# GpSimd takes over part of a weight split, and four blocks of matmuls move behind fifteen others

## The chip, the cores and the metric

The kernel runs on one core of one Trainium2 chip. The metric is the device time of one execution in microseconds, the median of several runs. The engines are named as the profile names them: PE is TensorE (PEld its weight loads), DVE is VectorE, ACT is ScalarE, POOL is GpSimd, SP is SyncE.

## The reference

Three layers run one after the other on x of 8 x 64 rows with 512 columns: a slot attention over a context of 8 x 1601 rows with a GRU step (three iterations), a 16-head self-attention, and a mixture of experts. Only the last one and the end of the second matter here. The mixture, cut to its core:

```python
def _expert(xf, w1, w3, w2):
    return jax.nn.silu(xf @ w1) * (xf @ w3) @ w2
logits = xf @ router_w + router_b
topk_vals, topk_idx = jax.lax.top_k(logits, 2)
gates = jax.nn.softmax(sparse, axis=-1)              # two experts of eight for each row
routed = jax.vmap(_expert, in_axes=(None, 0, 0, 0))(xf, routed_w1, routed_w3, routed_w2)
routed_out = jnp.einsum('etd,te->td', routed, gates)
shared_out = jax.vmap(_expert, in_axes=(None, 0, 0, 0))(xf, shared_w1, shared_w3, shared_w2).sum(axis=0)
return (routed_out + shared_out).reshape(B, S, D)
```

There are 512 rows, 8 routed experts and 2 shared ones. An expert has w1 and w3 of 512 x 256 and w2 of 256 x 512.

## The kernel before

All matrix products of the mixture are made of three fp16 passes: a number is written as a high and a low fp16 half, and high x high, high x low and low x high are summed. So every fp32 weight has to be split. The weights of an expert are six chunks of 128 x 512 numbers (`CHUNKS = 6`). The split of a chunk is a scaled copy to fp16 (high) and then scale x weight minus high (low).

The program is a row of stages. A stage is a block in which each engine has its own list of instructions; all engines start the next stage together, when the last of them has ended the one before. The stages that matter are `head_attention` (heads, the self-attention) and then `experts`.

In heads SP loads the weights of the first five routed experts (`EARLY = 5`) into `wall`, and GpSimd does one memset. The shared experts' weights were loaded earlier. PE, ACT and DVE pass eight groups of heads through scores, softmax and values.

In experts the work comes as 8 shared blocks (two shared experts, four tiles of 128 rows each; `NSB = 8`) and then 15 routed blocks (`NB = 15`). A routed block is 128 rows of one expert, gathered from all rows. Every engine walks over the blocks in the same order, with index b. PE does for block b: `up(b)` (12 matmuls of 512 columns), then `turn(b - 1)` (two transposes), then `down(b - 2)` (6 matmuls). ACT does `tanh_of(b)`, `turned_high(b - 1)` and for a routed block `y_out`, which copies the result out of PSUM and stores it in DRAM. DVE does `gated(b)`, `turned_low(b - 1)`, and for the second shared expert `shared_sum`. After each of the blocks 0 to 7, ACT (`wall_high`) and DVE (`wall_low`) split six chunks of the 48 of the routed weights. DVE's chunk n waits for ACT's chunk n, and ACT's chunk n waits for DVE's chunk n - 2, since `wall` is split in place: the high half of chunk n lies on the end of the fp32 numbers of chunk n - 2. The shared weights are split by one large instruction on ACT (`shared_high`, L1641) and one on DVE (`shared_low`, L1701) for each shared expert.

The places of the routed rows are worked out by DVE: `choose` (L1744 to L1750) picks the two experts of each row, and at b = 2 `find_places` (L1767 to L1784) makes `where_i` and releases `placed`. GpSimd waits for it and scatters the rows to DRAM with 8 indirect DMAs (L1626). SP then brings each routed block back with a transposing DMA (L1604) into one of four buffers. PE's first routed `up` waits for the whole split and for its rows. After the last store GpSimd gathers the results with 8 indirect DMAs (L1634), DVE adds them to the sum (L1809, L1810), and SP writes the output.

Of the kernel before, what the change touches and what calls it, by code (L numbers as in the profile page):

```python
# [49 lines left out]
EARLY = 5  # L50
ROOM = 10 * GB * 64 + DC * D
# [1195 lines left out]
def head_attention(nc, c, dram, slots, rows, folded, woT, big, e_all):  # L1247
# [3 lines left out]
    with ExitStack() as ctx:  # L1251
# [43 lines left out]
        @block.gpsimd  # L1295
        def _(pool):
            pool.memset(prob, 0.0).then_inc(zeroed, 1)

# [211 lines left out]

def raw_of(wall, n):

    return wall[:, 2 * CHUNKS * n + 3:2 * CHUNKS * (n + 1) + 3].rearrange("p s d -> p (s d)").bitcast(F32)


def experts(nc, c, dram, rows, out, e):
# [4 lines left out]
    with ExitStack() as ctx:  # L1521
# [3 lines left out]
        def sem(name):  # L1525
# [7 lines left out]
        ws = e.room[:, 0:NS * CHUNKS * D].bitcast(F16).rearrange("p (n i c d) -> p n i c d", n=NS, i=2, c=CHUNKS)  # L1533
# [4 lines left out]
        shared_raw = e.raw  # L1538
        got = in_1[:, 0:2 * RT * D].rearrange("p (j t d) -> p j t d", j=2, t=RT)
        ysb = in_1[:, 2 * RT * D:3 * RT * D].rearrange("p (b d) -> p b d", b=RT)  # L1540
# [4 lines left out]
        gs = in_1[:, 3 * RT * D:].bitcast(F16).rearrange("p (b i h r) -> p b i h r", b=2, i=2, h=HH)  # L1545
        spare = e.room[:, NS * CHUNKS * D:]
# [20 lines left out]
            placed, owned, scattered, ws_hi, ws_lo, wall_hi, wall_lo, hid_done, tanhd, g_done, g_turned, gs_hi, gs_lo, \  # L1567
            down_done, shared_out, y_copied, summed, o_out, dve_done = (sem(n) for n in (
                "x_ready", "x_turned", "x_out", "x_hi", "x_lo", "r_in", "x16_hi", "x16_lo", "routed", "consts", "picked", "counted",
                "gexp_in", "gexp_out", "gates_out", "placed", "owned", "scattered", "ws_hi", "ws_lo", "wall_hi", "wall_lo",  # L1570
# [7 lines left out]
        NALL = NSB + NB  # L1578
        NW = NE * CHUNKS

        def wall_raw(n):
            return wall[:, 2 * n + 3:2 * n + 5].rearrange("p s d -> p (s d)").bitcast(F32)
# [4 lines left out]

        def chunks_in(b):

            return (min(CHUNKS * b, NW), min(CHUNKS * (b + 1), NW))  # L1590

# [3 lines left out]
        def _(sp):  # L1595
# [5 lines left out]
            for k in range(NB):  # L1601
                if k >= 4:
                    sp.wait_ge(hid_done, NSB + k - 3)
# [7 lines left out]
        def _(pool):  # L1611
# [18 lines left out]
            pool.wait_ge(ws_lo, NS)  # L1630
            pool.wait_ge(ws_hi, NS)
# [6 lines left out]
        def _(act):  # L1638
            def shared_high(s):
                act.wait_ge(e.shared_in[s], 48)  # L1640
                act.activation(ws[:, s, 0].rearrange("p c d -> p (c d)"), shared_raw[s], ACT.Copy, scale=WS).then_inc(ws_hi, 1)  # L1641
# [352 lines left out]
```

## Time and profile before

| | us |
|---|---|
| median of 3 runs | 975.69 (975.63 to 976.13) |
| the profiled execution, its time | 976.91 |
| its span, first to last instruction | 975.2 |
| heads, from and to | 734.99 to 813.96 |
| experts, from and to | 813.96 to 975.2 |
| experts: PE's first routed block starts | 886.03 |
| experts: the last `up` ends | 948.55 |

The span is what the profile's clock shows from the first to the last instruction; the profiled execution took 1.7 us more than its span, and 1.2 us more than the median run. Places in the rows are microseconds from the start of the span.

### The profile page before, as it was taken

The page shows a single profiled execution, that of the slowest core. Times are in us where ns is not written, and L with a number is a line of the kernel's source. Part 1 is how long each engine was busy: PE and PEld are TensorE (multiplying, and loading weights), DVE is VectorE, ACT ScalarE, POOL GpSimd, SP SyncE. Part 2 cuts the span into 40 slices and gives each one's busy share as a digit, 9 for nine tenths or more (in the row PEclk, how much of TensorE's full clock was granted, in tenths as well). Part 3 has the DMA queues.
Part 4 walks back from the last instruction along what each step waited for, and adds up shares of the span by engine and source line. Part 5 has one row for each costly group of instructions (what it writes and reads, how often), then busy time and mean ns, then how long its engine had stood idle before and what let it go on. Part 6 is the DMA issues. An engine that isn't in the chain of part 4 may idle for free. (4 is left out here: it accounts for less than half of the span.)

```text
span 975.2 us, 37746 instructions
## 1 busy us (share of the span) xinstructions
PE 789.1 (81%) x17278; PEld 657.8 (67%) x17278; DVE 594.9 (61%) x1109; ACT 366.1 (38%) x714; POOL 145.8 (15%) x390
## 2 busy tenths in 40 slices
PE   3697789989889979889989797956797866786991
PEld 1445689889889979789979797856456644333440
DVE  2777456866776947857857746353425765895222
ACT  3676415324424315434335212011235523573330
POOL 3020111211313021304113111010000000130003
PEclk9799789999999999999999999987796985887996
DMA  9867970372380480843451806033349305041435
GB/s 343 320 131 133 242 144 5 52 148 96 64 228 5 68 224 4 139 154 53 58 186 31 197 4 132 5 114 103 121 87 300 100 20 180 18 130 33 128 89 161
DMA packets 178953, 115.74 MB, mean 119 GB/s; under 512 B 145196, under 2 KB 157540, under 8 KB 175596
## 3 DMA queue, kind: packets, MB, share of 16 engines
q1 hardware_dynamic: 166048, 100.45, 41.2%
q10 hardware_dynamic: 11004, 7.61, 2.6%
q0 software_dynamic: 1744, 5.27, 1.9%
q8 instruction: 136, 2.23, 0.9%
q14 instruction: 21, 0.17, 0.1%
HBM read 61.94 MB, written 12.85 MB: 77 GB/s over the span
## 5 line engine op out<-in xcount | busy, mean ns | idle before, releaser
L987 PE MATMUL score<-qa,ctxT 128*128 128x64 f16 x3744 | 122.6, 196 | 19.3 <-issue 11.6
L987 PEld LDWEIGHTS score<-qa,ctxT 128*128 128x128 f16 x3744 | 118.7, 100 | 21.7 <-issue 13.0
L1006 PE MATMUL score<-qa,unit 128*128 128x64 f16 (+1 forms) x2496 | 122.8, 197 | 9.9 <-issue 8.2
L1006 PEld LDWEIGHTS score<-qa,unit 128*128 128x128 f16 (+1 forms) x2496 | 121.4, 101 | 11.5 <-issue 11.3
L1006 PE MATMUL score<-scratch,unit 128*128 128x64 f16 (+1 forms) x1248 | 121.1, 197 | 3.1 <-issue 3.1
L938 PEld LDWEIGHTS gate<-hs,whhT 128*128 128x128 f16 x3456 | 112.3, 100 | 16.7 <-issue 10.7
L938 PE MATMUL gate<-hs,whhT 128*128 128x64 f16 x3456 | 114.6, 196 | 9.7 <-issue 9.2
L1006 PEld LDWEIGHTS score<-scratch,unit 128*128 128x128 f16 (+1 forms) x1248 | 114.9, 101 | 2.8 <-issue 2.8
L938 PE MATMUL gate<-qa,Bt 128*128 128x64 f16 x3456 | 105.2, 193 | 3.2 <-DVE qa L761 2.8
L938 PEld LDWEIGHTS gate<-qa,Bt 128*128 128x128 f16 x3456 | 102.6, 98 | 3.6 <-DVE qa L761 3.0
L516 ACT ACTIVATE unit<-unit,rrow 128x512 f16<-128x512 f32 x96 | 65.4, 716 | 34.3 <-POOL rrow L95 18.9
L683 DVE SCALAR_TENSOR_TENSOR unit<-unit,rrow 128x512 f16<-128x512 f32 x96 | 68.8, 753 | 14.4 <-ACT unit L516 12.7
L540 ACT ACTIVATE scratch<-scratch 128x832 f32<-128x832 f32 x24 | 21.5, 897 | 136.3 <-DVE scratch L723 136.3
L86 POOL TENSOR_TENSOR scratch<-scratch 128x64 f32<-128x64 f32 x24 | 12.3, 512 | 365.1 <-DVE scratch L81 365.1
L507 ACT ACTIVATE unit<-unit 128x512 bf16<-128x512 f32 x96 | 59.3, 620 | 17.8 <-DMA unit<-in_ctx_dram 17.8
L1843 PE MATMUL e_hid<-wall,unit 128*128 x180 | 43.6, 394 | 8.8 <-DVE wall L1707 8.8
L548 ACT ACTIVATE scratch<-gate 128x512 f32<-128x512 f32 x24 | 14.2, 593 | 96.3 <-PE gate L938 96.3
L722 DVE TENSOR_REDUCE scratch<-score 128x13 f32<-128x832 f32 x24 | 24.6, 1023 | 39.5 <-PE score L987 39.5
L938 PE MATMUL score<-hs,A 128*128 128x64 f16 x1152 | 40.3, 197 | 3.9 <-issue 3.9
L938 PEld LDWEIGHTS score<-hs,A 128*128 128x128 f16 x1152 | 39.0, 102 | 4.1 <-issue 4.1
L1843 PEld LDWEIGHTS e_hid<-wall,unit 128*128 128x128 f16 x180 | 18.2, 101 | 31.8 <-issue 11.9
L1712 DVE SCALAR_TENSOR_TENSOR ctxT<-ctxT,e_hid 128x256 f32<-128x256 f32 x23 | 9.6, 419 | 47.4 <-ACT ctxT L1655 47.4
(254 smaller groups left out, 1343.7 us busy)
## 6 DMA issues: line engine op xcount, KB each, us to landing
unit<-in_ctx_dram SPq DMA_DIRECT2D x23, 1024.0 KB, 9.8
wall<-in_L_ffn_routed_w_dram SPq DMA_DIRECT2D x24, 512.0 KB, 8.7
xg_scratch<-wall SPq DMA_DIRECT2D x1, 3840.0 KB, 15.0
y_scratch<-ctxT ACTq DMA_DIRECT2D x15, 256.0 KB, 2.0
ctxT<-in_L_xattn_gru_wih_dram SPq DMA_DIRECT2D x3, 1024.0 KB, 17.5
ctxT<-in_L_xattn_gru_whh_dram SPq DMA_DIRECT2D x1, 3072.0 KB, 26.0
ctxT<-in_L_attn_Wqkv_dram SPq DMA_DIRECT2D x12, 256.0 KB, 8.3
ctxT<-in_L_ffn_shared_w_dram SPq DMA_DIRECT2D x6, 512.0 KB, 6.2
```

The costliest lines, as they stand in the source:

```text
L86: st.after(st(pool.tensor_tensor(t, y, y, ALU.mult)))
L507: act.activation(unit[b % 3][:, t % 2].bitcast(BF16), raw_tile(b, t), ACT.Square, accum_out=ssq[:, t:t + 1]).then_inc(squares, 1)
L516: act.activation(high_half(b, t), raw_tile(b, t), ACT.Copy, scale=rrow[:, t:t + 1]).then_inc(tile_high, 1)
L540: act.activation(e32[n], e32[n], ACT.Exp, scale=SLOT_SCALE).then_inc(expd[n], 1)
L548: act.activation(rz[n], gate[n][:, 0, :], ACT.Tanh, scale=0.5 / WS).then_inc(rz_tanh[n], 1)
L683: dve.scalar_tensor_tensor(low_half(b, t), raw_tile(b, t), rrow[:, t:t + 1], high_half(b, t), ALU.mult, ALU.subtract).then_inc(tile_low, 1)
L722: st.after(st(dve.tensor_reduce(rowmax[n], s, AX, ALU.max)))
L938: mm = pe.matmul(dst[o], a, b, start=start, stop=True, skip_group_check=True)
L987: mm = pe.matmul(score[n][:, t * K:(t + 1) * K], a, q, start=(k == 0), stop=(k == 3 * DC - 1), skip_group_check=True)
L1006: mm = pe.matmul(score[n][:, dc * K:(dc + 1) * K], a, q, start=first, stop=True, skip_group_check=True)
L1712: st.after(st(dve.scalar_tensor_tensor(t, t, 1.0, hid[:, b % 2, 0:HH * P], ALU.add, ALU.mult)))
L1843: mm = pe.matmul(hid[:, b % 2], a, w, start=(n == 0), stop=(n == 3 * DC - 1))
```

## The change

Four things change. (1) GpSimd splits all 12 chunks of the shared experts and the first 26 of the 48 routed chunks (`BY_POOL = 26`), one chunk at a time with three instructions: a multiplication in place, a copy to fp16, a subtraction. The 12 shared chunks and 14 routed ones (`IN_HEADS = 14`) stand in the stage heads, 12 routed ones in the stage experts, behind GpSimd's small constants and ahead of its scatter. (2) ACT and DVE lose `shared_high` and `shared_low`; they split the other 22 routed chunks behind blocks 0 to 3, 5 or 6 at a time. (3) The order of blocks is now the 4 of the first shared expert, the 15 routed ones, and the 4 of the second shared expert (`LATE = 4`, `FIRST = 4`). The first shared expert's sums are now drained by DVE for themselves, 4 more `shared_sum`. (4) `got` and `ysb` move from ctxT to `room`, where the split shared weights no longer stand: those are split in place.

```diff
+BY_POOL = 26
+IN_HEADS = 14
@@ head_attention, GpSimd
             pool.memset(prob, 0.0).then_inc(zeroed, 1)
+            for n in range(NS * CHUNKS):
+                if n % CHUNKS == 0:
+                    pool.wait_ge(e_all.shared_in[n // CHUNKS], 48)
+                if n >= 2:
+                    pool.wait_ge(e_all.shared_split, n - 1)
+                split_on(pool, e_all, "shared", n, n, e_all.shared_split)
+            routed_on(pool, e_all, 0, IN_HEADS)
@@ new functions
+def split_on(pool, e, kind, n, count, done):
+
+    raw, high, low = halves_of(e, kind, n)
+    pool.tensor_scalar(raw, raw, WS, None, ALU.mult).then_inc(e.scaled, 1)
+    pool.wait_ge(e.scaled, count + 1)
+    pool.tensor_copy(high, raw).then_inc(e.high_made, 1)
+    pool.wait_ge(e.high_made, count + 1)
+    pool.tensor_tensor(low, raw, high, ALU.subtract).then_inc(done, 1)
+
+
+def routed_on(pool, e, first, end):
+
+    for n in range(first, end):
+        if n % CHUNKS == 0:
+            pool.wait_ge(e.wall_in[n // CHUNKS], 48)
+        if n >= 2:
+            pool.wait_ge(e.routed_split, n - 1)
+        split_on(pool, e, "routed", n, NS * CHUNKS + n, e.routed_split)
@@ experts
+        LATE = 4
+        FIRST = NSB - LATE
         def chunks_in(b):
 
-            return (min(CHUNKS * b, NW), min(CHUNKS * (b + 1), NW))
+            n = NW - BY_POOL
+            return (BY_POOL + n * b // FIRST, BY_POOL + n * (b + 1) // FIRST) if b < FIRST else (NW, NW)
+
+        def what(b):
+
+            if FIRST <= b < FIRST + NB:
+                return b - FIRST, None, None
+            return (-1, *divmod(b if b < FIRST else b - NB, RT))
@@ experts, GpSimd
+            routed_on(pool, e, IN_HEADS, BY_POOL)
             pool.wait_ge(e.zeroed, 16)
             pool.wait_ge(x16_hi, 1)
@@ experts, ACT
             def wall_high(first, end):
                 for n in range(first, end):
-                    if n % CHUNKS == 0:
+                    if n % CHUNKS == 0 or n == BY_POOL:
                         act.wait_ge(wall_in[n // CHUNKS], 48)
-                    if n >= 2:
-                        act.wait_ge(wall_lo, n - 1)
-                    act.activation(wall[:, 2 * n], wall_raw(n), ACT.Copy, scale=WS).then_inc(wall_hi, 1)
+                    if n < BY_POOL + 2:
+                        act.wait_ge(e.routed_split, n - 1)
+                    else:
+                        act.wait_ge(wall_lo, n - 1 - BY_POOL)
+                    raw, high, low = halves_of(e, "routed", n)
+                    act.activation(high, raw, ACT.Copy, scale=WS).then_inc(wall_hi, 1)
-            shared_high(0)
@@
-                if b == 1:
-                    shared_high(1)
-                if b >= NSB + 2:
-                    y_out(b - NSB - 2)
+                if FIRST <= b - 2 < FIRST + NB:
+                    y_out(b - FIRST - 2)
@@ experts, DVE
-            shared_low(0)
@@
-                    shared_low(1)
```

On GpSimd, from the memset of heads on to the gathers. Before:

```order
L1297 MEMSET ctxT 128x2048
L1251 UNCONDITIONAL_BRANCH
L1610 UNCONDITIONAL_BRANCH
L1613 MEMSET e_rank 128x1 x8
L1615 MEMSET e_block_no 128x1 x15
L1617 MEMSET e_sums 128x16 x2
L1618 AFFINE_SELECT room<-ones 128x128
L1626 DMA xg_scratch<-ctxT,e_where_i 1920x1024 x8
```

In the changed kernel the same stretch (the three rows of a chunk stand 26 times in heads, the last of them first below, and 12 times in experts):

```order
L1538 TENSOR_TENSOR wall<-wall 128x512
L1253 UNCONDITIONAL_BRANCH
L1659 UNCONDITIONAL_BRANCH
L1662 MEMSET e_rank 128x1 x8
L1664 MEMSET e_block_no 128x1 x15
L1666 MEMSET e_sums 128x16 x2
L1667 AFFINE_SELECT room<-ones 128x128
L1534 TENSOR_SCALAR wall<-wall 128x512
L1536 CAST wall<-wall 128x512
L1538 TENSOR_TENSOR wall<-wall 128x512
...
L1676 DMA xg_scratch<-ctxT,e_where_i 1920x1024 x8
```

The scatter stood directly behind the constants and now stands behind 36 instructions more.

On ACT, the start of experts (`ctxT<-e_hid` is `tanh_of`, `e_gTb` is `turned_high`, `wall<-wall` is `wall_high`). Before:

```order
L1641 ACTIVATE room<-ctxT 128x3072
L1676 COPY ctxT<-e_y 128x4x128 x4
L1678 CAST unit<-ctxT 128x2048
L1680 CAST ctxT<-ctxT 128x4x512
L1655 ACTIVATE ctxT<-e_hid 128x256
L1649 ACTIVATE wall<-wall 128x512 x6
L1641 ACTIVATE room<-ctxT 128x3072
L1655 ACTIVATE ctxT<-e_hid 128x256
L1661 CAST ctxT<-e_gTb 128x256
```

And in the changed kernel:

```order
L1720 COPY ctxT<-e_y 128x4x128 x4
L1722 CAST unit<-ctxT 128x2048
L1724 CAST ctxT<-ctxT 128x4x512
L1702 ACTIVATE ctxT<-e_hid 128x256
L1696 ACTIVATE wall<-wall 128x512 x5
L1702 ACTIVATE ctxT<-e_hid 128x256
L1708 CAST room<-e_gTb 128x256
L1696 ACTIVATE wall<-wall 128x512 x6
```

The two large activations are gone, and the first five chunks of ACT are now chunks 26 to 30, which wait for GpSimd's chunks 24 and 25.

On PE, the end of experts, from the last routed `up` on. Before, the `up`, then `turn` and `down` of what is left:

```order
L1843 MATMUL e_hid<-wall,unit 128x512 x2
L1852 MATMUL e_gTb<-ident,unit 128x128 x2
L1869 ISA
L1869 MATMUL e_y<-wall,ctxT 128x512
L1869 ISA
L1869 MATMUL e_y<-wall,ctxT 128x512 x2
```

In the changed kernel, the shared blocks at the end (`e_hid<-ctxT` is an `up` of the second shared expert):

```order
L1880 MATMUL e_hid<-ctxT,unit 128x512 x12
L1889 MATMUL e_gTb<-ident,unit 128x128 x2
L1908 MATMUL e_y<-ctxT,room 128x512 x6
L1880 MATMUL e_hid<-ctxT,unit 128x512 x12
L1889 MATMUL e_gTb<-ident,unit 128x128 x2
L1908 MATMUL e_y<-ctxT,room 128x512 x6
L1889 MATMUL e_gTb<-ident,unit 128x128 x2
L1908 MATMUL e_y<-ctxT,room 128x512 x12
```

The `down` of the last routed block now stands behind the `up` of two shared blocks, where before it stood behind none.

## Rows read from the trace of the kernel before

**Rows 1.** Busy us of PE, PEld, DVE, ACT, POOL in experts, up to the routed blocks.
```profile
834.05:886.03 51.98, 33.63 (x148) 15.66 (x146) 46.94 (x96) 34.32 (x64) 12.14 (x8) 0.85 0.22 61
```

**Rows 2.** The chain that ended last, around the first routed block: start, us, what.
```profile
884.38 1.30 DVE wall L1707 x2
...
886.03 5.04 PE e_hid L1843 x12
...
892.58 2.59 PE e_hid L1843 x12
...
896.69 2.59 PE e_hid L1843 x12
```

**Rows 3.** GpSimd in order of time, heads and experts: start, us, line, operation.
```profile
734.99 1.80 POOL L1297 MEMSET ctxT<- 128x2048 f32 x1 [59.38 <-POOLq L1098]
814.82 0.29 POOL L1618 TENSOR_SCALAR_AFFINE_SELECT room<-ones 128x128 f32<-128x128 f32 x1
850.05 4.24 POOL L1626 DMA_INDIRECT xg_scratch<-ctxT,e_where_i  x1 [34.93 <-DVE e_where_i L1779]
...
863.24 1.08 POOL L1626 DMA_INDIRECT xg_scratch<-ctxT,e_where_i  x1 [0.30 <-issue]
957.17 1.00 POOL L1634 DMA_INDIRECT ctxT<-y_scratch,e_where_i  x1 [92.85 <-DMA y_scratch<-ctxT]
```

**Rows 4.** GpSimd's arithmetic, memset and cast where DVE does not hold it up.
```profile
3.46 0.51 POOL L416 MEMSET tail<- 128x512 f32 x1
8.37 0.20 POOL L429 CAST pick<-ident 128x8 f16<-128x8 f32 x1
640.08 0.32 POOL L89 TENSOR_TENSOR scratch<-scratch 128x64 f32<-128x64 f32 x1
640.48 0.37 POOL L90 TENSOR_SCALAR scratch<-scratch 128x64 f32<-128x64 f32 x1
...
642.11 0.24 POOL L94 TENSOR_SCALAR scratch<-scratch 128x64 f32<-128x64 f32 x1
```

**Rows 5.** DVE and GpSimd in order of time, where both are busy.
```profile
253.99 4.53 DVE L683 SCALAR_TENSOR_TENSOR unit<-unit,rrow 128x512 f16<-128x512 f32 x6
254.15 0.73 POOL L86 TENSOR_TENSOR scratch<-scratch 128x64 f32<-128x64 f32 x1 [7.87 <-DVE scratch L81]
...
258.14 0.55 POOL L91 TENSOR_TENSOR scratch<-scratch 128x64 f32<-128x64 f32 x1
```

**Rows 6.** Groups of DVE in heads: busy us, mean ns, idle before.
```profile
L1393 DVE TENSOR_TENSOR ctxT<-room,t_stat 64x512 f32<-64x512 f32 x16 | 11.0, 686 | 0.5
L1406 DVE TENSOR_TENSOR ctxT<-unit,ctxT 128x512 f16<-128x512 f32 x4 | 2.8, 692 | 11.2 <-ACT ctxT L1338 11.2
L1373 DVE TENSOR_TENSOR unit<-unit,wall 128x512 f32<-128x512 f32 x4 | 2.5, 683 | 0.0
```

**Rows 7.** DVE and ACT in order of time in experts, up to the scatter.
```profile
831.85 2.29 DVE L1792 TENSOR_TENSOR ctxT<-ctxT 128x2048 f16<-128x2048 f32 x1
834.84 4.06 DVE L1707 SCALAR_TENSOR_TENSOR wall<-wall 128x512 f16<-128x512 f32 x6
...
838.08 2.75 ACT L1641 ACTIVATE room<-ctxT 128x3072 f16<-128x3072 f32 x1
...
848.96 0.17 DVE L1779 CAST e_where_i<-e_where 128x8 int32<-128x8 f32 x1
...
849.95 3.35 DVE L1701 SCALAR_TENSOR_TENSOR room<-ctxT,room 128x3072 f16<-128x3072 f32 x1
```

**Rows 8.** SP's transposing loads in order of time, and their median time to landing.
```profile
866.08 68.02 SPq L1604 DMA_TRANSPOSE unit<-xg_scratch  x15
...
unit<-xg_scratch SPq DMA_TRANSPOSE x15, 3.4
```

**Rows 9.** The chain that ended last, from the last result to its store.
```profile
953.65 0.60 ACT ctxT L1669
954.28 2.01 DMA y_scratch<-ctxT
```

More of the change, by code:

```diff
@@ L1508, in load_expert, with halves_of @@
                   weights[2][ex].rearrange("(c p) n -> p c n", p=P)).then_inc(landed, 16)
+def halves_of(e, kind, n):
+    if kind == "routed":
+        span, high, low = e.wall[:], 2 * n, 2 * n + 3
+        raw = span[:, low:low + 2]
+    else:
+        span, high, low = e.free[1].bitcast(F16).rearrange("p (s d) -> p s d", d=D), max(2 * n - 1, 0), 2 * n + 2
+        raw = span[:, low:low + 2]
+    return raw.rearrange("p s d -> p (s d)").bitcast(F32), span[:, high], span[:, low]
+def split_on(pool, e, kind, n, count, done):
[12 more added lines that the diff above has]
+        split_on(pool, e, "routed", n, NS * CHUNKS + n, e.routed_split)
 def raw_of(wall, n):
@@ L1586, in wall_half, with shared_half @@
             return span[:, bass.ds(reg, 1), 2 * chunk].rearrange("p a d -> p (a d)")
+        def shared_half(s, i, chunk):
+            return halves_of(e, "shared", CHUNKS * s + chunk)[1 + i]
         def chunks_in(b):
-            return (min(CHUNKS * b, NW), min(CHUNKS * (b + 1), NW))
+            n = NW - BY_POOL
[4 more added lines that the diff above has]
+            return (-1, *divmod(b if b < FIRST else b - NB, RT))
+        drained = [(0, t) for t in range(RT) if RT + t >= FIRST] + [(1, t) for t in range(RT)]
         block = ctx.enter_context(nc.Block())
@@ L1721, in turned_low, with shared_sum @@
                     .then_inc(gs_lo, 1)
-            def shared_sum(t):
-                dve.wait_ge(down_done, RT * (NS - 1) + t + 1)
+            def shared_sum(t, b):
+                dve.wait_ge(down_done, b + 1)
                 dve.scalar_tensor_tensor(rows[:, t], yb[:, t], 1.0 / (WS * GS), rows[:, t], ALU.mult, ALU.add).then_inc(shared_out, 1)
@@ L1802, in _ @@
                     turned_low(b - 1)
-                if RT * (NS - 1) + 2 <= b < RT * NS + 2:
-                    shared_sum(b - 2 - RT * (NS - 1))
+                if b >= 2 and what(b - 2)[0] < 0 and what(b - 2)[1:] in drained:
+                    shared_sum(what(b - 2)[2], b - 2)
                 wall_low(*chunks_in(b))
@@ L1857, in down @@
                 pe.wait_ge(gs_lo, b + 1)
-                k, (s, t) = b - NSB, divmod(b, RT)
+                k, s, t = what(b)
                 if 0 <= k < RT:
-                    pe.wait_ge(shared_out, k + 1)
+                    pe.wait_ge(shared_out, 1 + max(i for i, d in enumerate(drained) if d[1] == k and RT * d[0] + k < FIRST))
+                if k < 0 and b >= FIRST:
+                    pe.wait_ge(y_copied, 1 + max(i for i in range(NB) if i % RT == t))
                 if k >= RT:
@@ L1906, in _ @@
                     down(b - 2)
-                if b >= NSB - 2:
-                    know(b - NSB + 2)
+                if b >= FIRST - 2:
+                    know(b - FIRST + 2)
 class Named:
@@ L1946, in perceiver_kernel @@
         e.free = (words(big.ctxT[0]), words(big.ctxT[1]), in_last[:, RT * D:])
-        e.raw = [e.free[1][:, n * CHUNKS * D:(n + 1) * CHUNKS * D] for n in range(NS)]
+        e.raw = [e.free[1][:, (n * CHUNKS + 1) * D:((n + 1) * CHUNKS + 1) * D] for n in range(NS)]
         e.xg_d = nc.dram_tensor("xg_scratch", [NB * P, 2 * D], F16)
@@ L1958, in perceiver_kernel @@
         e.wall_in = [sem(f"wall_in{n}") for n in range(NE)]
+        e.scaled, e.high_made = sem("scaled"), sem("high_made")
+        e.shared_split, e.routed_split = sem("shared_split"), sem("routed_split")
         big.v_moved = sem("v_moved")
```

56 lines of the change are left out of this document (22 added, 34 removed).

## The prediction

> **What bounds the kernel now.** I read the windows of experts first. Between its first block and its first routed block DVE is busy 46.94 of 51.98 us, PE only 33.63 [rows 1]. The chain of waits says the same: the last two instructions of the weight split on DVE end at 885.68, and PE starts the routed blocks at 886.03 [rows 2]. From there PE is the bound: a block every 4.11 us (892.58 to 896.69) after a first one whose `up` takes 5.04 instead of 2.59 us, at the lower clock, since PE had idled [rows 2]. Behind the last `up` (948.55) comes a serial tail: the result is copied from 953.65 for 0.60 us, stored in 2.01 us [rows 9], and the gathers begin at 957.17 [rows 3]. So two things may be gained: the split may end earlier, and the tail may be covered by PE work. Third I read GpSimd: it does one memset in heads, is free from 736.79 to 813.96, and free again from 815.11 to the scatter at 850.05 [rows 3].
>
> **Part 1, the price of a chunk on GpSimd.** No row has these shapes, so I scale. An instruction of 8 columns takes 0.20 us, which I take as fixed. The product of two tensors takes 0.32 at 64 columns, so 0.20 + 8 x 0.12 = 1.16 at 512. A scalar instruction with two operations takes 0.24, so 0.20 + 8 x 0.04 = 0.52; the memset of 512 columns takes 0.51, which fits. The scalar instruction with one operation takes 0.37, so 0.20 + 8 x 0.17 = 1.56 [rows 4]. The subtraction is of the first kind. The copy to fp16 has a row only at 8 columns; its ends are 0.51 (the memset) and 1.56 (the slowest of one input). The multiplication has one operation, as L90's addition, but its operation is the one that the fast instruction begins with. I take 0.52 for both and keep 1.56 as a rival. Each instruction waits for the one before on a semaphore; the starts of L89 and L90 are 0.40 apart with 0.32 of work [rows 4], so 0.08 a step, 0.25 a chunk. A chunk: 0.52 + 0.52 + 1.16 + 0.25, so 2.45; with some allowance for the fp16 side 2.55.
>
> The Trainium skill, GPSIMD Engine Reference, section Engine selection, calls one-input work on GpSimd roughly line rate, without naming a slow form; L90's 0.37 against L94's 0.24 speaks against it. By the page a chunk would have my price, by L90 it would have 3.6.
>
> **Part 2, what a busy DVE adds.** Six GpSimd instructions that start while DVE works through six two-input instructions last from 254.15 to 258.69, 4.54 us [rows 5]. Undisturbed, at the 0.24 to 0.37 of their kinds in rows 4, they would take about 1.9 of work and 0.4 of steps: 2.3. So DVE's 4.53 us cost GpSimd 2.2: half of DVE's two-input time. The other end is all of it, since GpSimd's 0.73 for an instruction of about 0.3 ends just behind the DVE instruction that it met. I take three quarters.
>
> **Part 3, heads.** 26 chunks: 66.3 us. DVE has 24 two-input instructions there, 11.0 + 2.8 + 2.5 = 16.3 us [rows 6]; half to all of it is 8.2 to 16.3. From 736.79 GpSimd ends at 811 to 819 against 813.96 now. In the other direction: a DVE instruction that meets a GpSimd one waits for what is left of it. If it does at all, that is (0.52² + 0.52² + 1.16²)/(2 x 2.55) = 0.37 us for each of 24, 9 us, of which the loop over groups of heads passes most to the end of the stage. No row has a GpSimd instruction long enough to show it, so the ends are 0 and 9. All engines wait for the last one at the end of heads: I take +4, the stage ends at 818.
>
> **Part 4, up to the scatter.** GpSimd's constants take 1.15 us (to 815.11 [rows 3]), then 12 chunks take 30.6, and DVE's two-input work beside them is two of 2.29 us [rows 7] and some 18 small ones of about 0.17, as the cast in the same rows, 7.7 in all, of which three quarters are 5.8. GpSimd ends at 818 + 1.15 + 30.6 + 5.8 = 855.5. Now the wait that the change adds: ACT's first two chunks, 26 and 27, wait for GpSimd's chunks 24 and 25, its last two. They stand behind block 0's `tanh_of`, at about 834; queued behind them on ACT are block 1's `tanh_of`, and so DVE's block 1, six more chunks and `find_places`. Before, DVE's first chunk (834.84) to the end of L1779 (849.13) took 14.3 us, in which ACT's `shared_high` of 2.75 held up block 1 [rows 7]. Without it, with one chunk fewer (0.68) and ACT's own 0.6 ahead, placing ends 11.6 us behind GpSimd's last chunk: at 867.1. GpSimd starts the scatter 0.92 later, as now (849.13 to 850.05). The scatter takes 14.27 us now (850.05 to 864.32); its first DMA takes 4.24 where the last takes 1.08, and it lies under L1701, which ends at 853.30 [rows 3, 7]. L1701 is gone, so I take off 3.2: 11.1. The first transposing load starts 1.76 later (864.32 to 866.08) and lands after 3.4 [rows 8]. In sum 17.2 behind placing: the routed blocks start at 884.3, against 886.03. The split of ACT and DVE ends earlier (6 + 5 + 6 chunks behind placing's start, about 23 us behind GpSimd's last chunk, 878.8) and hides. So the gain at the routed blocks is 1.7 us, though the two engines have 26 + 12 chunks less to do.
>
> **Part 5, the tail.** The 15 routed blocks take 62.5 us as before (886.03 to 948.55); PE idles ahead of them in both. Before, the last `down` ended 5.1 us behind the last routed `up`. Now it stands behind two more `up`s: 3 x (4.11 - 2.59) for turns and downs plus 2 x 2.59 = 9.7. Copy, store and the start of the gathers follow as before (3.5 us), so the gathers start 13.2 instead of 8.6 us behind the last routed `up`: a loss of 4.6. The four shared blocks on PE take 16.4 and end 21.5 behind it; from the first gather to the end of the span it is 18.0 us now (957.17 to 975.2), so the gathers' own chain ends 31.2 behind it, and those blocks are hidden. Losing them from ahead of the routed blocks gains nothing more, as the scatter is late there. The four more `shared_sum` of 0.6 us fall where DVE waits.
>
> **Sum.** 886.03 becomes 884.3, -1.7; the tail +4.6; together +2.9 on the span of 975.2. The profiled execution took 976.91, the median run 975.69; I add to the median: 978.6.
>
> **The rivals.**
>
> (A) The sum above, by its own ends from 974 to 984. Chance 0.35.
>
> (B) GpSimd and DVE hardly meet. Each GpSimd instruction leaves steps between, and DVE's small ones slip in. Then heads ends as now, GpSimd's last chunk at 815.1 + 30.6 = 845.7, placing at 857.3, routed blocks at 874.5: -11.5 + 4.6 = -6.9, so 968.8, own range 966 to 973. It decides for faster when the last chunk ends before about 851. For it: half the price of rows 5 in heads fits into the free 77 us. Against: 16 of DVE's 24 in heads come in pairs of one line, so the second meets a GpSimd instruction that waited. Chance 0.28.
>
> (C) The one-operation multiplication is slow as L90: a chunk is 3.6. Heads: 736.8 + 93.6 + 12.2 = 842.6, +28.6; experts 842.6 + 1.15 + 43.2 + 5.8 = 892.8, routed at 921.6, +35.6 + 4.6: 1016. If it is only half as slow in between (3.1 a chunk): heads +16, last chunk at 874, routed at 902.6: 997. For it: the form is L90's. Against: one operation is no more work than two. Chance 0.25 for 990 and more.
>
> (D) The lock, both ways at full price. The GpSimd end in heads is then 819.4, and DVE's waits push the stage to 822; the last chunk is at 822 + 1.15 + 30.6 + 7.7 = 861.5, the routed blocks at 890.3: +4.3 + 4.6, 984.6, own range 982 to 990. Chance 0.12. The Trainium skill, SBUF — State Buffer, section Who interferes with whom, states this rule: a DVE instruction with two SBUF inputs and a GpSimd one that reads SBUF exclude each other for the whole instruction, whoever starts first. The trace agrees for one direction (0.73 for about 0.3) and is silent on the other.
>
> **How the numbers follow.** A measurement tells about 0.2% (2 us) from no change: 973.7 to 977.6. Faster: B without its edge, 0.27, and 0.03 of A: 0.30. The same: 0.13, nearly all of A. Slower: the rest of A, C and D, 0.57. The range from 967 to 1008 leaves out a little of B and the upper half of C.
>
> **What would show it.** In the profile after: a GpSimd chunk of 2.5 to 2.9 us in heads (C: above 3.1, seen in the scalar instruction alone); the start of experts at 814 to 820; ACT idle in experts from about 834 to GpSimd's last chunk, released by GpSimd; placing 11 to 12 us behind that; the first routed `up` 17 us further, released by the transposing load and not by DVE; gathers beside shared blocks, starting 13 us behind the last routed `up`. I am wrong if ACT's wait is short because GpSimd is faster than scaled, or if DVE's instructions in heads stretch beyond 0.4 us each.

## The result, and the profile after

The change makes the kernel slower: 1002.61 us (1002.05 to 1005.04, 4 runs) against 975.66 (4 runs), ratio 1.029, 95% interval 1.0259 to 1.0321. The forecast was slower, 978.6 us, with a range of 967 to 1008 in which the time lies; its likeliest case was too small by 24 us. What happened is rival C, nearly as it was priced between its two ends.

The windows of the changed kernel come first: heads, experts up to block 0, up to the first routed block, the 15 routed blocks, and the tail (us, then PE, PEld, DVE, ACT, POOL busy, granted clock, DMA share, GB/s).

```profile
736.55:831.00 94.45, 66.89 (x553) 48.84 (x550) 57.87 (x84) 33.77 (x51) 90.26 (x79) 0.70 0.32 99
831.00:845.60 14.60, 10.59 (x48) 9.72 (x49) 7.81 (x16) 6.04 (x6) 13.87 (x36) 0.50 0.88 285
845.60:905.50 59.90, 20.94 (x84) 9.62 (x84) 30.70 (x71) 15.23 (x30) 38.50 (x35) 0.67 0.16 53
905.50:968.30 62.80, 62.78 (x294) 30.36 (x295) 17.67 (x44) 16.23 (x40) 0.00 (x0) 0.96 0.40 106
968.30:1000.30 32.00, 20.91 (x102) 9.91 (x100) 14.54 (x28) 5.40 (x14) 7.64 (x8) 0.88 0.39 123
```

The fourth line is the undisturbed part: 62.8 us for 15 routed blocks, against 62.5 before (886.03 to 948.55). The span grew by 25.1 us, and 19.5 of them lie ahead of it (905.52 against 886.03), 5.4 in the tail behind it (32.0 against 26.65). Heads lasts 94.5 us with GpSimd busy for 90.3 of them; before it ended at 813.96, 77.2 us behind its memset [rows 3]. In the third line, where the split of the weights kept DVE busy nine tenths of the time before [rows 1], every engine now has long gaps: PE works 20.9 of 59.9 us, ACT 15.2. Somebody waits there, and the waits from 831.0 to 905.6 say for whom (engine, line, released by; us, times, longest).

```profile
ACT wall L1696 <- POOL wall L1538: 26.1, 2, 23.4
PEld e_gTb L1889 <- DVE unit L1753: 25.1, 2, 24.8
PE e_gTb L1889 <- DVE room L1758: 24.3, 1, 24.3
DVE wall L1745 <- ACT wall L1696: 22.7, 2, 20.1
...
POOL xg_scratch L1676 <- DVE e_where_i L1817: 12.3, 1, 12.3
```

Read it from the first row: ACT's first two chunks (L1696) wait for GpSimd's last two (L1538), and DVE and PE wait behind ACT. Whoever reads the second and third row alone will blame DVE. GpSimd's own instructions, undisturbed, at the end of its share, and the scatter after it:

```profile
872.85 1.15 POOL L1538 TENSOR_TENSOR wall<-wall 128x512 f16<-128x512 f32 x1
873.97 1.49 POOL L1534 TENSOR_SCALAR wall<-wall 128x512 f32<-128x512 f32 x1
875.53 0.61 POOL L1536 CAST wall<-wall 128x512 f16<-128x512 f32 x1
876.22 1.15 POOL L1538 TENSOR_TENSOR wall<-wall 128x512 f16<-128x512 f32 x1
...
889.70 1.13 POOL L1676 DMA_INDIRECT xg_scratch<-ctxT,e_where_i  x1 [12.32 <-DVE e_where_i L1817]
...
898.91 1.01 POOL L1676 DMA_INDIRECT xg_scratch<-ctxT,e_where_i  x1 [0.30 <-issue]
981.56 1.00 POOL L1682 DMA_INDIRECT room<-y_scratch,e_where_i  x1 [81.64 <-DMA y_scratch<-room]
```

A chunk is 876.22 minus 872.85, 3.37 us. The subtraction takes 1.15 as scaled (1.16), the cast 0.61 near the low end taken for it (0.52), and the one-operation multiplication 1.49 where 0.52 was taken and 1.56 kept as the rival [rows 4]. Beside DVE's two-input instructions in heads, both sides grow. The groups of the changed kernel in heads (busy us, mean ns):

```profile
L1402 DVE TENSOR_TENSOR ctxT<-room,t_stat 64x512 f32<-64x512 f32 x16 | 15.3, 954 | 0.5
L1411 DVE COPY wall<-t_value 32x512 f32<-32x512 f32 x16 | 10.4, 678 | 3.3 <-PE t_value L1482 3.1
...
L1388 DVE TENSOR_TENSOR room<-t_score,t_stat 128x512 f32<-128x512 f32 x8 | 5.5, 691 | 0.3
...
L1415 DVE TENSOR_TENSOR ctxT<-unit,ctxT 128x512 f16<-128x512 f32 x4 | 4.2, 1040 | 12.2 <-ACT ctxT L1347 12.2
L1382 DVE TENSOR_TENSOR unit<-unit,wall 128x512 f32<-128x512 f32 x4 | 4.1, 1073 | 0.0
```

L1402, L1415 and L1382 are the three groups of rows 6 under new numbers: 15.3, 4.2 and 4.1 us against 11.0, 2.8 and 2.5 [rows 6], 7.3 us more. The other two have one input in PSUM (`t_value`, `t_score`) and did not grow. Who is held up by whom shows in a stretch of experts of the changed kernel:

```profile
851.63 2.28 DVE L1829 TENSOR_TENSOR ctxT<-ctxT 128x2048 f16<-128x2048 f32 x1
851.66 3.60 POOL L1534 TENSOR_SCALAR wall<-wall 128x512 f32<-128x512 f32 x1
```

GpSimd's multiplication starts 0.03 us behind DVE's subtraction and lasts 3.60, close to 2.28 + 1.49: it stood still for nearly all of the DVE instruction.

### The profile page after: what moved, and what is told of

Read it like the earlier page. It is cut to its first block and busy times, and to the rows that moved or that the text cites. A ratio compares the mean times of both kernels' runs of the same rounds, so it can differ in the third digit from the quotient of the medians.

```text
span 1000.3 us, 37801 instructions
## 1 busy us (share of the span) xinstructions
PE 793.7 (79%) x17278; PEld 661.7 (66%) x17278; DVE 586.1 (59%) x1085; ACT 346.8 (35%) x686; POOL 274.4 (27%) x504
## 5 line engine op out<-in xcount | busy, mean ns | idle before, releaser
L940 PEld LDWEIGHTS gate<-hs,whhT 128*128 128x128 f16 x3456 | 110.2, 99 | 14.9 <-issue 8.3
L1534 POOL TENSOR_SCALAR wall<-wall 128x512 f32<-128x512 f32 x26 | 43.1, 1659 | 0.0
```

Source lines behind the costliest of these rows:

```text
L940: mm = pe.matmul(dst[o], a, b, start=start, stop=True, skip_group_check=True)
L1534: pool.tensor_scalar(raw, raw, WS, None, ALU.mult).then_inc(e.scaled, 1)
```

## The experiments

Eleven kernels were run, each against the kernel before in the same session. The table gives the lengths of three stretches in the profiled execution: heads (from the end of its memset), from there to the first routed `up`, and from that to the end of the span, read to within 0.2 us.

```
kernel           heads  to routed  to the end  median  ratio (95%)
before            77.2    72.1       89.2      975.66
changed           94.5    74.5       94.8     1002.61  1.0290 (1.0259 to 1.0321)
e1_two_op         88.0    64.8       93.1      982.39  1.0076 (1.0037 to 1.0115)
e2_late0          94.5    77.1       90.1     1000.47  1.0249 (1.0217 to 1.0281)
e3_less           87.3    56.7       92.3      974.73  0.9982 (0.9954 to 1.0009)
e4_two_op_20      88.0    55.1       93.5      975.66  0.9987 (0.9959 to 1.0015)
e5_psum           83.9    54.2       95.1      969.77  0.9925 (0.9907 to 0.9943)
e6_memset         80.1    54.4       95.2      970.85  0.9930 (0.9906 to 0.9954)
e7_early          81.1    51.8       94.4      966.39  0.9894 (0.9876 to 0.9912)
e8_early_late0    81.1    57.0       89.8      970.33  0.9927 (0.9895 to 0.9960)
e9_before_early   79.9    69.8       89.0      974.92  0.9960 (0.9932 to 0.9988)
e10_order         77.2    64.9       93.4      974.53  0.9969 (0.9940 to 0.9999)
e11_share         81.0    48.6       94.2      963.40  0.9832 (0.9791 to 0.9873)
```

The kernel before had medians from 975.66 to 977.78 in these sessions, so ratios are compared, not medians. A profile is one execution: heads took 77.2 us in the kernel before and in e10_order and 79.9 us in e9_before_early, though the stage is the same in all three and GpSimd does nothing in it but its memset. A length of heads is thus good to about 3 us, and a single profile can be the fastest or the slowest of its kernel's runs.

### The form of the multiplication (e1_two_op)

```diff
-    pool.tensor_scalar(raw, raw, WS, None, ALU.mult).then_inc(e.scaled, 1)
+    pool.tensor_scalar(raw, raw, WS, 0.0, ALU.mult, ALU.add).then_inc(e.scaled, 1)
```

Expected:

> The changed kernel, with the multiplication of a GpSimd chunk written with two operations (times the scale, plus 0.0) instead of one. The shares and the order are as in the changed kernel. Theory T1 (the one-operation form is slow by itself: 1.49 us undisturbed where the two-operation form should take about 0.5): a chunk takes 2.4 to 2.6 us instead of 3.37, 26 chunks in heads end at or before 820 instead of 831, GpSimd's last chunk at about 856, the routed blocks start 28 us behind it at about 884, and the whole takes 976 to 982. Theory T2 (the time went to collisions with DVE, and the form is no matter): the multiplication stays above 1.3 us or the instructions only wait longer, heads end at 828 or later, and the whole stays at 995 to 1003.

Measured: 982.39 us, ratio 1.0076. A second operation, which adds nothing to the result, brings the instruction from 1.49 to 0.61 us. GpSimd of e1_two_op in order of time, at the place where it meets nobody:

```profile
738.08 1.15 POOL L1538 TENSOR_TENSOR ctxT<-ctxT 128x512 f16<-128x512 f32 x1
739.21 0.61 POOL L1534 TENSOR_SCALAR ctxT<-ctxT 128x512 f32<-128x512 f32 x1
739.89 0.61 POOL L1536 CAST ctxT<-ctxT 128x512 f16<-128x512 f32 x1
740.58 1.15 POOL L1538 TENSOR_TENSOR ctxT<-ctxT 128x512 f16<-128x512 f32 x1
```

A chunk is now 2.50 us (740.58 minus 738.08), the price of the prediction (2.55) within 0.05. About 20 of the 27 us are gone, so T1 holds for the size. It misses the end of heads, for which it gave 820 or earlier, and with it the start of the routed blocks (889.5 instead of about 884) and by 0.4 us the upper end of its time. GpSimd's last chunk in heads indeed ended at 810.4, but heads ended at 824.7, with GpSimd waiting for the others (e1_two_op):

```profile
POOL e_rank L1662 <- POOLq L1253: 14.3, 1, 14.3
...
ACT wall L1696 <- POOL wall L1538: 12.9, 2, 10.7
POOL xg_scratch L1676 <- DVE e_where_i L1817: 12.3, 1, 12.3
```

Something besides GpSimd's length holds heads up. The wait of ACT is smaller by half but still there.

### How much GpSimd should take (e3_less, e4_two_op_20)

```diff
# e3_less: the one-operation form
-BY_POOL = 26
-IN_HEADS = 14
+BY_POOL = 8
+IN_HEADS = 8
# e4_two_op_20: the two-operation form
-BY_POOL = 26
-IN_HEADS = 14
+BY_POOL = 20
+IN_HEADS = 15
```

Expected of e3_less:

> The changed kernel with the slow one-operation chunks, but GpSimd takes only 20 of them (12 shared and 8 routed), all in heads, and none in experts; ACT and DVE split the other 40 routed ones. Theory T1 (what cost the time is that GpSimd's chain ends late): 20 chunks of 3.62 end at about 809, heads end at 814 to 822, ACT has no wait for GpSimd in experts, the routed blocks start at 872 to 885, and the whole takes 960 to 982. Rival T2 (collisions while GpSimd works beside DVE cost the loss, here as much per chunk in heads): heads still end at 824 or later, since DVE's own chain ended at 824 in the changed kernel, and the whole takes 980 to 990.

Expected of e4_two_op_20:

> The two-operation form, and GpSimd takes 27 chunks in heads (12 shared, 15 routed) and only 5 in experts. Theory T1: with chunks of 2.5 to 2.9 us GpSimd ends heads at 806 to 818 and its five chunks in experts by 835, when ACT first asks for them, so ACT does not wait; placing then ends 12 to 20 us behind the start of the first block instead of 11.4 behind GpSimd's last chunk, the routed blocks start at 868 to 880, and the whole takes 958 to 972. Rival T2 (two-way collisions with DVE): heads end at 824 or later and the whole takes 975 or more.

Measured: 974.73 and 975.66 us, ratios 0.9982 and 0.9987, no change that can be told. In both, ACT no longer waits for GpSimd (in e4_two_op_20 its last chunk ended at 838.5, ACT asks for the first time at 847.2), and the way from heads to the routed blocks shrinks from 74.5 to 56.7 and 55.1 us. So the late GpSimd chain was the cause of the wait, slow form or not. But both kernels are stuck in heads: 87.3 and 88.0 us, though GpSimd was through at 808.5 and 812.6. For e4_two_op_20 the rival's "heads end at 824 or later" came true (824.4), and T1's times, 958 to 972, were missed by that. For e3_less T1 held (974.7 us, routed blocks from 879.0), with the end of heads just past its 822 (822.3), and the rival's 980 to 990 did not come. That 20 slow chunks and 27 fast ones give the same heads says that GpSimd's length isn't what counts.

### The lock between DVE and GpSimd (e5_psum, e6_memset)

```diff
# e5_psum, against e4_two_op_20: the scores stay in PSUM (in short; the sum behind the exponentials reads ek too)
-                dve.tensor_tensor(e[:, k % 2], s, stat[:, k % 2, 0]...
+                dve.tensor_tensor(s, s, stat[:, k % 2, 0]...
-                ek = e[:, k % 2].rearrange("p g k -> p (g k)")
+                ek = score[:, k % 2, :]
-                    ins = dve.tensor_tensor(prob[half, k % 2, :, half], e[half, k % 2],
+                    ins = dve.tensor_tensor(prob[half, k % 2, :, half], ek[half],
-                    pe.wait_ge(shifted, k - 1)            # PE, ahead of the scores k
+                    pe.wait_ge(prob_out, 2 * (k - 1))
# e6_memset, against e4_two_op_20: in heads, for each chunk (in short)
-    pool.tensor_scalar(raw, ...); pool.tensor_copy(high, raw); pool.tensor_tensor(low, raw, high, ...)
+    pool.memset(raw, 0.0)     # five times, each behind the one before
```

Expected of e5_psum:

> The kernel of e4_two_op_20, with the scores in heads kept in PSUM: the shifted scores, their exponentials and the input of the product with 1/total (L1402) stay in t_score instead of going to SBUF (room). Nothing of GpSimd's work changes. Theory T1 (a DVE instruction with two SBUF inputs and a GpSimd instruction exclude each other, and in heads this costs DVE its 9.25 us of stretched instructions, 5.4 of them in L1402): the 16 instructions of L1402 go back from 1.03 to about 0.69 us, L1382 and L1415 stay above 1.0, heads end at 817 to 820 instead of 824.4, and the whole is 5 to 8 us shorter than e4_two_op_20, 966 to 971. Rival T2 (the stretching is contention for SBUF of any kind, or comes from the semaphores and the write to SBUF): L1402 stays above 0.85, heads end at 823 or later and the whole is within 2 us of e4_two_op_20.

Expected of e6_memset:

> The kernel of e4_two_op_20, with each of GpSimd's 27 chunks in heads replaced by five memsets of 128x512 fp32, so that it leaves out the split of those weights: GpSimd is busy for about as long (five of 0.51 us) and writes SBUF but reads none. Theory T1 (what stretches DVE is GpSimd instructions that read SBUF): DVE's instructions in heads all take 0.69 us, and heads end at 812 to 816 as in the kernel before, the whole is about 9 us shorter than e4_two_op_20: 964 to 969. Rival T2 (any GpSimd work beside DVE stretches it): L1402 has a mean above 0.85 and heads end at 820 or later, the whole 972 to 978.

Measured: ratios 0.9925 and 0.9930, against 0.9987 for e4_two_op_20. e5_psum kept T1's numbers (heads end at 819.2, 969.8 us). DVE's three groups in heads, first of e5_psum (the product is L1403 there), then of e6_memset:

```profile
L1403 DVE TENSOR_TENSOR ctxT<-t_score,t_stat 64x512 f32<-64x512 f32 x16 | 11.0, 689 | 0.5
...
L1382 DVE TENSOR_TENSOR unit<-unit,wall 128x512 f32<-128x512 f32 x4 | 4.5, 1191 | 0.0
L1416 DVE TENSOR_TENSOR ctxT<-unit,ctxT 128x512 f16<-128x512 f32 x4 | 2.9, 737 | 12.4 <-ACT ctxT L1347 12.4
```

```profile
L1402 DVE TENSOR_TENSOR ctxT<-room,t_stat 64x512 f32<-64x512 f32 x16 | 11.0, 686 | 0.5
...
L1415 DVE TENSOR_TENSOR ctxT<-unit,ctxT 128x512 f16<-128x512 f32 x4 | 2.8, 693 | 12.0 <-ACT ctxT L1347 12.0
L1382 DVE TENSOR_TENSOR unit<-unit,wall 128x512 f32<-128x512 f32 x4 | 2.5, 684 | 0.0
```

In e4_two_op_20 the product L1402 took 16.5 us (mean 1028 ns). With one input in PSUM it takes 11.0, under the same GpSimd work, while L1382, whose inputs stayed in SBUF, is still at 1191 ns (1149 in e4_two_op_20). So the write to SBUF is not what stretches the product. (L1416 fell to 737 ns as well, which T1 had not expected: only some of its four instructions met GpSimd; in e7_early, with the same stage, three of them do and take 1.05 us on average.) With GpSimd only writing, all three are back at the numbers of rows 6. And the memsets aren't held up either; all 135 of them last 524 ns (e6_memset):

```profile
L1540 POOL MEMSET wall<- 128x512 f32 x30 | 15.7, 524 | 1.7
L1540 POOL MEMSET ctxT<- 128x512 f32 x24 | 12.6, 524 | 1.4
```

So T1 holds and T2 falls: a DVE instruction with two inputs in SBUF and a GpSimd instruction that reads SBUF shut each other out, in both directions (the other direction is the 3.60 us above). This is the lock in what follows. The Trainium skill, SBUF — State Buffer, section Who interferes with whom, states it so, with the exception of instructions that only write; these runs agree, with 524 ns and 686 ns.

Two numbers of e6_memset were missed. It was to have heads at 812 to 816 and 964 to 969 us in all, and has 80.1 us of heads (819.4) and 970.85. No DVE instruction is longer there than in the kernel before. Its heads are as long as those of e9_before_early (79.9), in which GpSimd is idle there, and both have the same lower granted clock of PE in the second quarter of heads, 0.74 against 0.91 before. So these 3 us come without GpSimd too, and nothing lays them to the memsets; two profiles of one stage with GpSimd's split (e5_psum and e7_early) differ by 2.8 us too, at 0.71 and 0.77. Why the clock is lower in some executions is open.

### The order of the blocks (e2_late0, e10_order)

```diff
# e2_late0, against the changed kernel
-        LATE = 4
+        LATE = 0
# e10_order, against the changed kernel: GpSimd splits nothing (in short)
-BY_POOL = 26
-IN_HEADS = 14
+BY_POOL = 0
+IN_HEADS = 0
-            routed_on(pool, e, IN_HEADS, BY_POOL)
+            shared_high(0, CHUNKS)             # ACT, ahead of block 0; DVE: shared_low(0, CHUNKS)
+                shared_high(*second(b))        # one chunk behind each of six routed blocks
```

Expected of e2_late0:

> The changed kernel with the second shared expert's four blocks back ahead of the routed blocks (LATE = 0), GpSimd's share as in the changed kernel. Theory T1 (GpSimd's late last chunk and the scatter behind it set the start of the routed blocks at 905.5, and PE has over 35 us of idle time ahead of it): four more blocks of about 4.1 us fit into the idle time, the routed blocks start at 905 to 908, and the tail is 4.6 us shorter: 996 to 1000 against 1002.6. Theory T3 (the blocks behind the routed ones are worth their time): the routed blocks start 10 to 16 us later and the whole takes 1008 or more.

Expected of e10_order:

> The change's order alone: the second shared expert's four blocks behind the routed ones as in the changed kernel, but GpSimd splits nothing; ACT and DVE split the first shared expert's six chunks ahead of block 0, the 48 routed ones over the first four blocks, and the second shared expert's beside the routed blocks. Theory T1 (the order costs 4.6 us in the tail and gives back what ACT and DVE no longer do ahead of the routed blocks: four gates of about 1.7 us and 2.3 us of the second shared expert's split, 9 us): heads end at 812 to 816 with all DVE instructions at 0.69, the routed blocks start at 874 to 880, the tail is 13 instead of 8.6 us up to the gathers, 968 to 975 in all, so the order alone is a gain of 1 to 7 us and all the loss is the GpSimd split's. Rival T3 (the order is a loss by itself): 977 or more.

Measured, e2_late0: 1000.47 us, ratio 1.0249 against 1.0290 for the changed kernel; the two intervals overlap a little. T1's direction holds, and the time is 0.5 us above its 996 to 1000; T3's 1008 did not come. In the profile the stretch from the first routed block to the end is 4.7 us shorter (90.1 against 94.8), and the routed blocks start 2.6 us later (heads and the way behind it, 171.6 against 169.0), just behind the last split of a weight (910.4, the first `up` at 910.8): with four more blocks' gates on DVE the split came last.

Measured, e10_order: 974.53 us, ratio 0.9969. The order alone is a small gain, and its parts can be read in the table: the way to the routed blocks is 64.9 us instead of 72.1, and the rest 93.4 instead of 89.2. Minus 7.2 plus 4.2 is -3.0, 0.3% as timed, and every number of T1 was kept. Nothing is stretched on DVE in heads: it is busy for 50.64 us there (the third engine figure of the first line), against 57.87 in the changed kernel.

```profile
735.51:812.70 77.19, 59.35 (x553) 43.38 (x550) 50.64 (x84) 33.35 (x51) 0.01 (x1) 0.80 0.39 121
812.70:877.60 64.90, 32.03 (x130) 19.77 (x130) 54.63 (x118) 39.91 (x68) 9.76 (x34) 0.67 0.39 122
```

So the whole loss of the change, and some 3 us more, goes with GpSimd's part of it, as far as the two parts simply add up.

### Placing earlier, and the best version (e7_early, e8_early_late0, e9_before_early, e11_share)

In e4_two_op_20 the routed blocks waited for the chain placing, scatter, transposing load (placed at 862.0, first routed `up` at 879.5), and not for the split, which ended at 876.6. Placing needs only the choice of experts, known at 845.5.

```diff
# e7_early, against e5_psum; e9_before_early has the same against the kernel before
-                if b == 2:
+                if b == 1:
                     find_places()
-                if b == 1:
+                if b == 0:
                     pe.wait_ge(picked, 1)
# e8_early_late0, against e7_early: LATE = 0
# e11_share, against e7_early: BY_POOL = 24, IN_HEADS = 19
```

Expected of e7_early:

> The kernel of e5_psum, with placing one block earlier: PE counts behind block 0 instead of block 1 and DVE finds the places ahead of block 1's gate instead of block 2's. Theory T1 (the scatter sets the start of the routed blocks, and placing sets the scatter): placing ends 5 to 6 us earlier, the scatter and the transposing loads with it, until the split of the weights on ACT and DVE is the last to come (876.6 in e4_two_op_20, less what heads gain): the routed blocks start 2 to 5 us earlier than in e5_psum, 962 to 968 in all. Rival: DVE's seven chunks and the gates behind placing come as much later, and the split delays the routed blocks by what placing gave: within 2 us of e5_psum.

Expected of e8_early_late0:

> The kernel of e7_early with the second shared expert's blocks ahead of the routed blocks again (LATE = 0). Theory T1 (the late blocks save nothing while PE waits for the scatter or the split): the tail is 4.6 us shorter; PE has 24 us of idle time ahead of the routed blocks, into which four blocks of 4.1 fit, but ACT's and DVE's gates of four more blocks (1.7 us each on DVE) push the split back by some 7 us: the routed blocks start 2 to 8 us later, so the whole is within 4 us of e7_early either way. Rival (PE's own chain is what counts once nothing waits): 8 us slower or more than e7_early.

Expected of e9_before_early:

> The kernel before, untouched but for placing one block earlier (PE counts behind block 0, DVE finds the places ahead of block 1's gate): no GpSimd split, no late blocks. Theory T1 (before, the split on ACT and DVE ends at 885.7 and sets the start of the routed blocks; placing is not what bounds it): the routed blocks start within 2 us of 886.0 and the time is the same as before, within 3 us, so that what early placing gives in the e7 kernel it gives only once GpSimd has taken work from DVE. Rival: the scatter's 14 us beside DVE slow the split, and moving them changes the end of the split by more than 3 us in either direction.

Expected of e11_share:

> The kernel of e7_early with GpSimd taking 19 routed chunks in heads instead of 15 and still 5 in experts, so that ACT and DVE have 24 left instead of 28. In e7_early GpSimd ended at 806.0 in heads that ended at 816.8. Theory T1 (the routed blocks wait for the split on ACT and DVE): GpSimd's last chunk in heads at 816 to 818, heads end at 817 to 820, the split ends 2 to 3 us earlier behind the end of heads, and the whole is 0 to 2 us shorter than e7_early, 963 to 967. Rival T2 (four more chunks meet DVE's last instructions of heads, L1416 and L1382, which have two SBUF inputs, and the gain is lost there): 2 us slower or more than e7_early.

Measured: e7_early 0.9894 against 0.9925 for e5_psum. The way from heads to the routed blocks is 2.4 us shorter, the time lies in T1's 962 to 968, and the last to come is now the split, as expected: PE's longest wait there (e7_early) is

```profile
PE e_hid L1881 <- DVE wall L1746: 9.9, 1, 9.9
```

e8_early_late0: 0.9927, with T1 within its 4 us. In the profiles the routed blocks start 5.2 us later and the rest is 4.6 us shorter, which would make the order worth next to nothing once the split is the bound. But both profiled executions are the fastest of six, and e8_early_late0's six runs spread from 964.6 to 975.8; by the ratios the late blocks are worth some 3 us, as in e10_order, and the interval (0.9895 to 0.9960) overlaps that of e7_early. So between 0 and 4 us is all that can be said.

e9_before_early: 0.9960, a gain of 1 to 7 us where I had expected no change within 3. Its profiled execution cannot tell from where: the routed blocks start at 885.5, in T1's range, with the split still last (885.0), and the way to them is 2.3 us shorter (69.8 against 72.1), but heads, which the edit does not touch, is 2.7 longer. Whether the rival (the scatter's place beside DVE's split) is behind the gain was not settled.

e11_share: 0.9832, interval 0.9791 to 0.9873, the fastest kernel of the study: four chunks more on GpSimd filled the end of heads without lengthening it (81.0 us against 81.1), and the split ended sooner (48.6 against 51.8). That is 3.5 us from the start of heads to the end of the span, where T1 had 0 to 2; by the ratios, of two sessions, it is more. It beats both kernels, the one before by 1.7% (its windows, heads and up to the routed blocks):

```profile
739.68:820.70 81.02, 62.00 (x552) 45.62 (x550) 53.66 (x84) 32.49 (x51) 75.81 (x93) 0.77 0.37 115
820.70:869.30 48.60, 31.10 (x130) 19.41 (x130) 40.63 (x88) 22.15 (x38) 22.25 (x49) 0.69 0.46 152
```

## Why the prediction was right or wrong

**The direction** was right, but not by the forecast's sum. The chain was right: GpSimd's last chunk sets ACT, ACT sets placing, placing sets the scatter. The sum, though, had the routed blocks 1.7 us earlier than before and all of the loss in the tail (+4.6); they start 19.5 us later, and the tail's 5.4 is the small part. **The size** was wrong, 978.6 against 1002.6, mainly by one term. That 1002.6 lies in the range is due to rival C, for which the range was drawn up to 1008; the likeliest case's own ends were 974 to 984.

**Part 1, the term that failed.** The step was "the multiplication has one operation, as L90's addition, but its operation is the one that the fast instruction begins with. I take 0.52 for both". The row of the same form, L90, was in hand, and gave 1.56; 1.49 was measured. "One operation is no more work than two" was an argument, the row was a measurement. e1_two_op shows that it is the form alone: the same multiplication takes 0.61 with a second operation. The sign named for C, a chunk above 3.1 us in heads, seen in the scalar instruction alone, is what the trace had: 3.62. The rest of the price was right: 1.15 for the subtraction (1.16), 0.61 for the cast (0.52), 2.50 for the chunk with the fast form (2.55). With the true chunk of 3.37, 26 chunks in heads cost 21.3 us more than priced and the 12 in experts 9.8.

**Part 2, what DVE costs GpSimd.** The step took three quarters of DVE's two-input time, 12.2 us in heads. Measured in the changed kernel: 3.62 minus 3.37 us a chunk, 6.5 us; in e1_two_op 2.83 minus 2.50, 8.6 us. That is about the low end given (8.2) or below it, so three quarters was too much: it hid a part of the error of part 1. In experts about 4.5 was measured against 5.8 (twelve chunks from 832.40 to 877.37).

**Part 3, heads.** Predicted end 818, measured 831.06. It adds up: +21.3 for the form and -5.7 for the collisions is 15.6 on GpSimd's own end (815.3 by the prediction's terms, 830.8 measured). The stage had been taken to end 2.7 us behind GpSimd, and it ended with it, so 13.1 of the 15.6 remain. The other direction was taken too low. The step's own formula gave 9 us for what DVE loses, and that is what the fast form shows (9.2 us in the three groups of e4_two_op_20, 0.38 each), but it took +4 for the stage. In the changed kernel GpSimd was so late that DVE's 7.3 us of stretch were hidden under it: DVE's last instruction in heads ended at 824.1. With the fast form they come to light: 88.0 us of heads, although GpSimd is idle for the last 14, against 77.2 to 79.9 without GpSimd's work and 80.1 with memsets. So the lock costs the stage 8 to 11 us there, and the +4 was too small by 4 to 7. Rival D had the mechanism right, and GpSimd's own loss too high (16.3 us for 8.6); with the fast form its 984.6 would have been nearer than 978.6: e1_two_op's ratio of 1.0076 makes 983 us of 975.7, with an interval from 979 to 987.

**Part 4, up to the scatter**, was right nearly step by step. Placing ended 11.4 us behind GpSimd's last chunk (predicted 11.6, though its terms add up to 11.5). The scatter took 10.2 (11.1): its first DMA took 1.13 instead of 4.24 [rows 3], as had been reckoned, and the other seven were 0.9 us faster than before. And the first routed `up` came 28.1 behind the last chunk (28.8), released by the transposing load. From the predicted 884.3 to the measured 905.5: 13.1 from heads, 8.8 from the twelve chunks in experts, -0.7 from the way behind.

**Part 5, the tail.** The gathers started 13.3 us behind the last routed `up` (13.2), and the end came 32.0 behind it (31.2): a loss of 5.4 us against the 4.6 said. The number is near, but the step "those blocks are hidden" is wrong. DVE's and GpSimd's instructions at the end of the changed kernel:

```profile
981.56 1.00 POOL L1682 DMA_INDIRECT room<-y_scratch,e_where_i  x1 [81.64 <-DMA y_scratch<-room]
...
990.39 0.95 POOL L1682 DMA_INDIRECT room<-y_scratch,e_where_i  x1 [0.30 <-issue]
991.42 0.69 DVE L1763 SCALAR_TENSOR_TENSOR unit<-e_y,unit 128x512 f32<-128x512 f32 x1 [2.11 <-remote]
992.03 0.74 DVE L1845 SCALAR_TENSOR_TENSOR unit<-room,e_gates,unit 128x512 f32<-128x512 f32 x1
```

The additions of the gathered rows (L1845) stand on DVE behind the last `shared_sum` (L1763), and that one waits for the last shared block's `down` (the profile names no releaser; in kernel.py it is the wait of L1762). So DVE began to add 10.5 us behind the first gather, where it began 4.8 us behind it before, and then waited for no gather at all. In e2_late0, without late blocks, it waits for them:

```profile
DVE unit L1845 <- DMA room<-y_scratch,e_where_i: 14.9, 4, 10.1
```

From the first gather to the end it is 18.7 us now, 18.3 in e2_late0 and 18.0 before. The late blocks thus set the end, and that this costs less than 1 us is luck: the two chains end at nearly the same time. Additions placed between the shared sums were not tried. That "losing them from ahead of the routed blocks gains nothing more, as the scatter is late there" fits e2_late0 (no slower with them back) and has its limit in e10_order, where ACT and DVE were the bound and the order gave 7.2 us ahead and cost 4.2 behind.

**The rivals.** C was given 0.25 and came true: 1002.6 lies between its 997 (3.1 a chunk) and its 1016 (3.6). Its end for 3.6 was too high by the chunk, 3.37 instead of 3.6 (9 us for 38 chunks), and by the collisions (7 us). B (968.8) needed the collisions to be rare; with the fast form they cost heads 8 us or more. What the chances should have said is that C had a row on its side and A an argument.

## What to carry to other kernels

Price an instruction by the row of its own form, even at another size, and let an argument about the work in it only widen the range. An idle engine is not free room: count what its instructions read, and which instructions of the busy engine read two SBUF operands; putting one of them into PSUM (here the scores) took it out of the way and gave 6 us. Ask too what stands behind the moved work on the other engines: here the last additions stood behind it. When work is moved to a slow engine in front of a shared chain, give it what it can finish before the others first ask; 20 slow chunks cost nothing here (and gained nothing), 38 cost 27 us.

## What the runs showed of the hardware

- GpSimd's scalar instruction on 128x512 fp32 takes 1.49 us with one operation and 0.61 with two (multiply, then add 0.0), other things equal. The Trainium skill, GPSIMD Engine Reference, section Engine selection, calls one-input work roughly line rate; 0.61 fits that, beside the 0.68 us that DVE takes for a copy of 512 columns (L1411), and 1.49 does not. Why the form with one operation is the slower one was not shown.
- GpSimd's memsets of SBUF (524 ns, 135 of them) neither held up a two-input DVE instruction (686 ns) nor were held up by one.
- The lock works for small instructions too: in the changed kernel DVE's subtraction of 128x4 numbers lasted about as long as the GpSimd instruction it met (below); in e4_two_op_20, with GpSimd idle, the same line took 0.15 us.

```profile
850.48 1.20 POOL L1538 TENSOR_TENSOR wall<-wall 128x512 f16<-128x512 f32 x1
850.58 1.12 DVE L1788 TENSOR_TENSOR e_col<-e_col 128x4 f32<-128x4 f32 x1
```
